# Moving the side work of a scan loop to other pairs, with the FFN gates two pairs apart

## What was changed

Side work goes to other slots on every engine. The four FFN gates stand at 39, 43, 47, 51 (before 35, 37, 39, 41), their matmuls at 37 to 49 (34 to 40). The second hidden FFN layer runs in three slots a tile and the last FFN matmul at 13 and 14 (16 and 17). The second half of the u projection goes from 10 and 11 to 18 and 19, behind the output projection in the same bank, and SiLU of u and z from 12 to 20; the B and C projection goes from 30 and 31 to 36 and 37; most of the rest moves by two to four slots. The second quarter of y is kept in the last tile of `fg`, which the last gate writes over. The core of the diff, with the new waits:

```diff
     def y_home(k):
-        return fo[:, :, :].rearrange("p j d -> p (j d)") if k == 1 else dd[:, 1, 0, :]
+        return fg[:, FK - 1, :] if k == 1 else dd[:, 1, 0, :]
...   TensorE: project_u, project_out, prepare, feed, feed_end
             elif k == 0:
-                pe.wait_ge(uz_read.sem, uz_read.at(s, hh))
+                pe.wait_ge(uz_read.sem, uz_read.at(s, 1))
+                pe.wait_ge(mo_read.sem, mo_read.at(s - 2))
...
-                    pe.wait_ge(uz_read.sem, uz_read.at(s + 2, NH))
+                    pe.wait_ge(uz_read.sem, uz_read.at(s + 2, 1))
...
-            if at in (10, 11):
-                project_u(s, 1, 2 * (at - 10))
+            if at in (18, 19):
+                project_u(s, 1, 2 * (at - 18))
...
-            if at == 24:
+            if at == 26:
                 project_x(s, b)
-            if at in (26, 28):
+            if at in (28, 30):
                 project_dt
-            if at in (30, 31):
+            if at in (36, 37):
                 project_bc
-            if at in (38, 40):
+            if at in (42, 44):
                 project_z
...
-            if at in (25, 27, 29, 31):
+            if at in (27, 29, 31, 33):
                 f_first
-            if at in (34, 36, 38, 40):
-                f_second(s, (at - 34) // 2)
-            if at in (43, 44, 47, 48, 51, 52, 55, 56):
+            if at in (37, 41, 45, 49):
+                f_second(s, (at - 37) // 4)
+            if at in (52, 53, 55, 56, 58, 59, 61, 62):
                 f_hidden1
...
-            if at in (0, 1, 4, 5, 8, 9, 12, 13):
+            if at in (0, 1, 3, 4, 6, 7, 9, 10):
                 f_hidden2
-            if at in (16, 17):
+            if at in (13, 14):
                 f_third
...   ScalarE: copy_y, prepare, finish, feed, feed_end
             elif k == 1:
-                act.wait_ge(sp_rest.sem, sp_rest.at(s + 1))
-                act.wait_ge(fo_added.sem, fo_added.at(s - 2))
+                act.wait_ge(f3_ready.sem, f3_ready.at(s - 2))
...
-            if at in (6, 12):
+            if at in (6, 20):
                 read_uz
-            if at == 12:
+            if at == 20:
                 silu_u; silu_z
-            if at in (27, 29):
+            if at in (29, 31):
                 read_dtp
-            if at == 29:
+            if at == 31:
                 softplus_exp; softplus_ln
-            if at == 32:
+            if at == 34:
+                softplus_kept(s)
+            if at == 38:
                 read_bc(s, b)
-                softplus_kept(s)
-            if at in (39, 41):
+            if at in (43, 45):
                 read_uz (z)
...
-            if at in (26, 28, 30, 32):
+            if at in (28, 30, 32, 34):
                 f_read (first)
-            if at == 32:
+            if at == 36:
                 f_activate (SiLU)
-            if at in (45, 49, 53, 57):
+            if at in (54, 57, 60, 63):
                 f_read (hidden 1)
-            if at == 57:
+            if at == 63:
                 f_activate (GELU)
-            if at in (2, 6, 10, 14):
+            if at in (2, 5, 8, 11):
                 f_read (hidden 2)
-            if at == 14:
+            if at == 11:
                 f_activate (GELU)
...   VectorE: f_gate, prepare, feed, mix_end
+            if m == FK - 1 and not last_step:
+                dve.wait_ge(y_merged.sem, y_merged.at(s + 1, 2))
...
-            if at == 35:
+            if at == 39:
                 softplus_mask(s, b)
-            if at in (35, 37, 39, 41):
-                f_gate(s, (at - 35) // 2)
+            if at in (39, 43, 47, 51):
+                f_gate(s, (at - 39) // 4, last_step)
-            if at == 16:
+            if at == 17:
                 mix_stats(s, b)
...   GpSimd
-            if at == 35:
+            if at == 40:
                 split_b(s, b)
-            if at == 37:
+            if at == 41:
                 dt_sum(s, b)
                 dt_times_u(s, b)
```

More of the change, by code:

```diff
@@ L545, in prepare @@
                 project_u(s, 0, 2 * (at - 4) + 1)
-            if at in (10, 11):
-                project_u(s, 1, 2 * (at - 10))
-                project_u(s, 1, 2 * (at - 10) + 1)
-            if at == 24:
+            if at in (18, 19):
+                project_u(s, 1, 2 * (at - 18))
+                project_u(s, 1, 2 * (at - 18) + 1)
+            if at == 26:
                 project_x(s, b)
-            if at in (26, 28):
-                project_dt(s, (at - 26) // 2)
-            if at in (30, 31):
-                project_bc(s, b, at - 30)
-            if at in (38, 40):
-                project_z(s, (at - 38) // 2)
+            if at in (28, 30):
+                project_dt(s, (at - 28) // 2)
+            if at in (36, 37):
+                project_bc(s, b, at - 36)
+            if at in (42, 44):
+                project_z(s, (at - 42) // 2)
         def sum_y(s, at):
@@ L570, in feed @@
         def feed(s, at):
-            if at == 23:
+            if at == 25:
                 f_turn(s)
-            if at in (25, 27, 29, 31):
-                f_first(s, (at - 25) // 2)
-            if at in (34, 36, 38, 40):
-                f_second(s, (at - 34) // 2)
-            if at in (43, 44, 47, 48, 51, 52, 55, 56):
-                m, k = divmod((43, 44, 47, 48, 51, 52, 55, 56).index(at), 2)
+            if at in (27, 29, 31, 33):
+                f_first(s, (at - 27) // 2)
+            if at in (37, 41, 45, 49):
+                f_second(s, (at - 37) // 4)
+            if at in (52, 53, 55, 56, 58, 59, 61, 62):
+                m, k = divmod(at - 52, 3)
                 f_hidden1(s, m, 2 * k)
@@ L582, in feed_end @@
         def feed_end(s, at):
-            if at in (0, 1, 4, 5, 8, 9, 12, 13):
-                m, k = divmod((0, 1, 4, 5, 8, 9, 12, 13).index(at), 2)
+            if at in (0, 1, 3, 4, 6, 7, 9, 10):
+                m, k = divmod(at, 3)
                 f_hidden2(s, m, 2 * k)
                 f_hidden2(s, m, 2 * k + 1)
-            if at in (16, 17):
-                f_third(s, at - 16)
+            if at in (13, 14):
+                f_third(s, at - 13)
         for at in range(NT):
@@ L688, in softplus_exp @@
             act.wait_ge(fo_added.sem, fo_added.at(s - 3))
-            act.wait_ge(y_merged.sem, y_merged.at(s - 2, 2))
             nc.scalar.activation(ex, z[:, b, :, :], ACT.Exp, scale=-1.0).then_inc(sp_exp.sem, 1)
@@ L761, in prepare @@
                 copy_turned(s)
-            if at in (6, 12):
-                read_uz(s, b, (at - 6) // 6)
-            if at == 12:
+            if at in (6, 20):
+                read_uz(s, b, at // 20)
+            if at == 20:
                 silu_u(s, b)
-            if at == 25:
+            if at == 27:
                 read_x(s)
-            if at in (27, 29):
-                read_dtp(s, b, (at - 27) // 2)
-            if at == 29:
+            if at in (29, 31):
+                read_dtp(s, b, (at - 29) // 2)
+            if at == 31:
                 softplus_exp(s, b)
                 softplus_ln(s, b)
-            if at == 32:
+            if at == 34:
+                softplus_kept(s)
+            if at == 38:
                 read_bc(s, b)
-                softplus_kept(s)
-            if at in (39, 41):
-                read_uz(s, b, NH + (at - 39) // 2)
+            if at in (43, 45):
+                read_uz(s, b, NH + (at - 43) // 2)
         def finish(s, b, at):
-            if at == 12:
+            if at == 20:
                 silu_z(s, b)
@@ L791, in feed @@
         def feed(s, at):
-            if at == 22:
+            if at == 24:
                 f_normalize(s)
-            if at == 24:
+            if at == 26:
                 f_copy(s)
-            if at in (26, 28, 30, 32):
-                f_read(f1_ready, f1_read, "w1_s", g2_gelu, s - 1, s, (at - 26) // 2)
-            if at == 32:
+            if at in (28, 30, 32, 34):
+                f_read(f1_ready, f1_read, "w1_s", g2_gelu, s - 1, s, (at - 28) // 2)
+            if at == 36:
                 f_activate(s, f1_read, f_silu, fr, ACT.Silu)
-            if at in (45, 49, 53, 57):
-                f_read(g1_ready, g1_read, "h1_s", f_gated, s, s, (at - 45) // 4)
-            if at == 57:
+            if at in (54, 57, 60, 63):
+                f_read(g1_ready, g1_read, "h1_s", f_gated, s, s, (at - 54) // 3)
+            if at == 63:
                 f_activate(s, g1_read, g1_gelu, fg, ACT.Gelu)
         def feed_end(s, at):
-            if at in (2, 6, 10, 14):
-                f_read(g2_ready, g2_read, "h2_s", g1_gelu, s, s, (at - 2) // 4)
-            if at == 14:
+            if at in (2, 5, 8, 11):
+                f_read(g2_ready, g2_read, "h2_s", g1_gelu, s, s, (at - 2) // 3)
+            if at == 11:
                 f_activate(s, g2_read, g2_gelu, fg, ACT.Gelu)
@@ L915, in f_stat, with f_gate @@
             stats(s, 2, lambda j: Xj(s, j), f_stats)
-        def f_gate(s, m):
+        def f_gate(s, m, last_step):
```

(34 more changed lines are left out.)

## What the kernel has to compute

```python
x = x + layernorm(mamba(layernorm(x)))
x = x + layernorm(ffn(layernorm(x)))
...
# mamba: xn = rmsnorm(x); u, z = split(xn @ in_proj.T); u = silu(conv4(u) + conv_b)
#   dt, B, C = split(u @ x_proj.T); dt = softplus(dt @ dt_proj.T + dt_b)
#   h[t] = exp(dt[t]*A) * h[t-1] + dt[t]*B[t]*u[t]   (256 channels x 32 states)
#   y[t] = sum over states of h[t]*C[t] + u*D;  out = x + (y*silu(z)) @ out_proj.T
# ffn: h = silu(x@w1.T*w1_s) * (x@w2.T*w2_s); h = gelu(h@h1.T*h1_s)
#   h = gelu(h@h2.T*h2_s); out = h@w3.T*w3_s
```

## The kernel as it stood

| | before |
|---|---|
| median of 3 runs | 4467.2 us |
| the profiled execution | 4480.94 us, span 4479.1 us |
| TensorE (matmuls) busy | 3565.7 us (80%) |
| VectorE busy | 3448.5 us (77%) |
| ScalarE busy | 2395.6 us (53%) |
| GpSimd busy | 2045.5 us (46%) |
| `drive`, VectorE, 512 of them | 1212 ns each, 620.4 us |
| `scan`, VectorE, 512 of them | 2287 ns each, 1170.7 us |
| one step of the first layer (start of the FFN output multiply, line 930, in two successive steps) | 1001.68 to 1144.17 us |

### One profiled run, no edit

One profiled execution on the slowest core, in us unless ns is written; L12 is line 12 of the kernel. 1 busy time (PEld: TensorE's weight loads), 2 busy tenths in 40 slices (PEclk: granted clock), 3 DMA queues, 4 the chain that ended last, 5 costly groups with the idle time before them and its releaser, 6 DMA issues. The chain is left out here.

```text
span 4479.1 us, 52898 instructions
## 1 busy us (share of the span) xinstructions
PE 3565.7 (80%) x12735; PEld 1346.5 (30%) x12839; DVE 3448.5 (77%) x5407; ACT 2395.6 (53%) x3659; POOL 2045.5 (46%) x1351
## 2 busy tenths in 40 slices
PE   3777767777767767677677589999999969999999
PEld 1222222222222222222222223333333324444444
DVE  2888888888888888888884288888888857766776
ACT  2665665656665666656663146666666633333333
POOL 2777777677777777677773112221222120000000
PEclk7888888888888888888877679898999879999999
DMA  3111111111111111111111111111111100000000
GB/s 113 55 47 60 61 50 44 51 58 57 43 47 58 62 48 47 48 57 58 44 51 37 73 58 58 42 46 58 57 43 44 58 29 3 5 7 5 5 7 7
DMA packets 104355, 201.78 MB, mean 45 GB/s; under 512 B 7406, under 2 KB 30846, under 8 KB 103710
## 3 DMA queue, kind: packets, MB, share of 16 engines
q1 hardware_dynamic: 104094, 199.50, 12.7%
HBM read 161.25 MB, written 37.29 MB: 44 GB/s over the span
## 5 line engine op out<-in xcount | busy, mean ns | idle before, releaser
L1059 POOL TENSOR_TENSOR state<-state,c_rep 128x1024 f32<-128x1024 f32 x512 | 1220.3, 2390 | 578.8 <-DVE state L909 548.5
L909 DVE TENSOR_TENSOR_SCAN state<-decay,p_drive 128x1024 f32<-128x1024 f32 x512 | 1170.7, 2287 | 73.7 <-DVE p_drive L901 46.7
L731 ACT ACTIVATE decay<-dt_rep,a_neg 128x511 f32<-128x511 f32 x1030 | 677.8, 712 | 458.0 <-DVE state L909 422.0
L1742 DVE TENSOR_REDUCE row_max<-p_scores 128x1 f32<-128x512 f32 x1088 | 686.3, 680 | 163.4 <-PE p_scores L1488 161.5
L1636 ACT ACTIVATE probs_T<-p_scores_T 128x512 f32<-128x512 f32 x1024 | 564.4, 597 | 346.3 <-PE p_scores_T L1506 341.8
L901 DVE TENSOR_TENSOR p_drive<-dtu_rep,p_drive 128x1024 f32<-128x1024 f32 x512 | 620.4, 1212 | 140.5 <-PE p_drive L444 88.1
L1488 PE MATMUL p_scores<-k_stack,q_stack 72*128 72x512 bf16 x1088 | 455.9, 431 | 31.6 <-DMA q_stack<-q_k_scratch 19.3
L1506 PE MATMUL p_scores_T<-q_stack,k_stack 75*128 75x512 bf16 x1024 | 417.7, 418 | 54.4 <-DMA q_stack<-minus_max_parts 42.8
L444 PE MATMUL p_drive<-b_parts,pick_b 128*128 128x512 bf16 x409 | 173.8, 433 | 318.3 <-DVE state L909 317.3
L2215 ACT ACTIVATE gated<-p_gate 128x512 f32<-128x512 f32 x272 | 162.4, 597 | 407.0 <-PE p_gate L2127 401.3
L2469 POOL TENSOR_SCALAR e_rstd<-e_mean_var 128x4 f32<-128x4 f32 x34 | 7.7, 228 | 776.8 <-DVE e_mean_var L2275 776.8
(11 more groups left out here) (237 smaller groups left out, 4938.3 us busy)
## 6 DMA issues: line engine op xcount, KB each, us to landing
c_rep<-c_scratch SPq DMA_DIRECT2D x136, 256.0 KB
dt_rep<-dt_scratch SPq DMA_DIRECT2D x132, 256.0 KB
dtu_rep<-dt_scratch SPq DMA_DIRECT2D x132, 256.0 KB
k_stack<-q_k_scratch SPq DMA_DIRECT2D x216, 96.0 KB
q_stack<-q_k_scratch SPq DMA_DIRECT2D x216, 96.0 KB
dt_scratch<-dt_dtu SPq DMA_DIRECT2D x34, 512.0 KB, 5.6
q_k_scratch<-q_k_parts SPq DMA_DIRECT2D x36, 384.0 KB, 2.8
w<-w_in SPq DMA_DIRECT2D x1, 4456.0 KB, 13.9
```

What stands on the lines that cost most here:

```text
L731: nc.scalar.activation(dA[:, i % RA, 1:], dt_rep[:, k % 2, i % 2, 1:], ACT.Exp, scale=a_neg[:, i:i + 1]).then_inc(decayed.sem, 1)
L909: nc.vector.tensor_tensor_scan(flat(pair(hs, j)), flat(pair(dA, j)), flat(p_dr[j % 2][:, :, :]), 0.0, ALU.mult, ALU.add).then_inc(scanned. ...
L1059: nc.gpsimd.tensor_tensor(pair(hs, j), pair(hs, j), crep[:, j % NG0, :].unsqueeze(1).broadcast_to([P, 2, T]), ALU.mult)\
L1742: nc.vector.tensor_reduce(mx[:, j, h:h + 1], p_s[i % 3][:, :], AX.X, ALU.max).then_inc(maxed.sem, 1)
```

## Measured

Run time went up by 1.5%.

The kernel became slower: 4533.65 us, median of 4 runs, against 4465.44 us before; the ratio of the means is 1.0149 (95% interval 1.0129 to 1.0168).

The account below looks back on a forecast made before the run. VectorE was taken to set the first layer's pace, about 127 us of a 142.5 us step its own, the rest waits. Terms: 95 + 10 - 15 = 90 us less, 4467 - 90 = 4377 us, range 4340 to 4425.

Parts of the forecast that it names:

- waits at the FFN gates: First layer, VectorE: 104.7 us of waiting over 16 steps; two pairs between gates were to remove about 95 us.
- wait at the FFN output: First layer: 51.5 us, from a matmul group held by GELU; moved 1.5 pairs earlier, about 10 us remain as gain.
- small new waits of TensorE: At the new bank order of u and the tighter hidden layers: some 15 us cost in all.
- longest spread wait: Spread of B behind the first FFN matmul's last tile, held by exp and ln on ScalarE (3.58 us): stays.
- opposite case: Tighter hidden layers hold TensorE beyond a pair; three more 3.6 us waits, 16 steps, 170 us: about 4535 us; slower 0.06.

## Looking back

### Why the prediction was wrong

**The main cause.** The FFN gates, two pairs apart, take the slots up to 51 (64 slots a step, two for each pair of a drive and a scan on VectorE), so the first hidden FFN layer ends at slot 62 and its GELU on ScalarE stands at 63, directly in front of the second hidden layer at slot 0. TensorE idled 3.78 us for this GELU, 56.8 us over the loop where it had not waited before. Then it ran eight passes in 6.33 us instead of 3.70, at a granted clock of 0.58, and the spreads of B behind them came late: VectorE waited 4.06 us at pair 2 of every second step, and its waits at pairs 2 to 6 rose from 8.6 to 76.2 us over the loop. With the gates, and the chain behind them, put back to one pair apart (GELU at 57) the kernel took 0.9931 of the time before, where the change takes 1.0149 of it. With the gates two pairs apart, but the second hidden layer and the last FFN matmul a pair later, it took 0.9956.

The forecast's terms beside what VectorE's timeline shows over the loop:

| term | forecast, us | measured, us |
|---|---|---|
| waits at the FFN gates | -95 | -88.8 |
| wait at the FFN output, less what comes at the output projection's reader and at pair 8 | -10 | +24.5 |
| small new waits of TensorE (spreads at pairs 2 to 6) | +15 | +67.6 |
| longest spread wait and its neighbours (pairs 14 to 18) | 0 | +21.2 |
| softplus mask on VectorE, 2.43 instead of 1.20 us, 16 times | not in it | +19.7 |
| drain behind the last scan | not in it | +11.2 |

**The step that failed: small new waits of TensorE at the tighter hidden layers, some 15 us.** The forecast gave no row for this term. It says nothing of the first GELU, which the moved chain puts at the step's last slot. That brought a wait for ScalarE's whole read, table load and GELU (3.9 us) into TensorE's program, with slow passes behind it. With matmuls that only filled this idle time the eight passes took 3.70 us, the wait at pair 2 fell from 4.06 to 1.25 us and the ratio from 1.0149 to 1.0100. The forecast's opposite case (hidden layers that hold TensorE beyond a pair, several spreads a step late, about 4535 us) is near in kind to what happened; it was given 6 in 100. That its time agrees with the 4533.65 us measured is luck: it took three waits of 3.6 us a step and the full gain elsewhere, where the runs show more and smaller waits, the mask and the drain.

**The gates: they were said to wait because each matmul needs the gate before it, one pair earlier.** The sum was about right, but it was not the spacing that brought it. Of 95 us expected the gates' waits gave 88.8 (104.7 to 15.9). But with the gates one pair apart, all other moves kept, they did not wait at all in the loop. What stood ahead of the fourth gate, which waits longest in this step (3.58 us), is in TensorE's timeline of before:

```profile
1055.73 2.08 PE L436 MATMUL p_pre<-rms_normed_T,w_z 128*128 128x512 f32 x2 [3.95 <-ACT z L659]
1057.60 1.91 PE L505 MATMUL p_ffn<-ffn_in_T,w 128*128 128x512 f32 x2
```

The gate's matmul (L505) stood in program order behind a z projection that waited 3.95 us for ScalarE. At the first gate the matmul was not the last to come: the SiLU on ScalarE ended at 1041.36 and the gate started at 1041.45. The change moved the z projection back by four slots (38 and 40 to 42 and 44) and took the B and C reads from ScalarE's queue ahead of the SiLU (32 to 38), as the forecast said of these reads. It also put each gate's matmul two slots ahead of its gate instead of one, and that stayed so with the gates one pair apart. Which of these moves did most was not tried.

**The FFN output: its wait was to move to the output projection's reader, 2 to 3 us a step, with half a microsecond at pair 8.** Right in kind, wrong in size: the 51.5 us went and 28.1 us came at the reader (1.8 us a step). But pair 8 waited 2.99 us a step, 47.9 in all, so a gain of 10 us became a loss of 24.5. TensorE's wait for the second GELU is not new (62.4 us before, 60.5 after). But the last matmul, moved from slot 16 to 13, now stands with the output projection and the spread of pair 8 behind its first half, which took 3.78 us at a clock of 0.50 instead of 1.95. With the last matmul alone a pair later both waits all but went and the ratio was 1.0024. With the second half of the u projection put back at slots 10 and 11, and both SiLUs at 12, its work fell into this GELU: the idle time in front of the matmul was 0.35 us instead of 3.79 and the ratio 1.0067.

**The longest spread wait was to stay.** Right for the longest: 4.41 us at pair 18 of the change, 4.11 us a pair earlier before. But pairs 14 to 18 together waited 21.2 us more; the cause stays open.

**The account.** The table sums to +55.4 us, against +56.2 us between the two profiled spans. Part of that closeness is chance: in the loop the rows make 44.2 us where the last scan ends 48.6 us later, and behind the drain 3.7 us come back. The drain was not in the forecast: TensorE waits 4.00 us for the first GELU there too, and the second hidden layer starts 4.45 us after the last scan ends, where before the change it started 1.04 us ahead of that end.

The Trainium skill, page "TensorE: Matmul & The Clock Gate", section "What's actually happening", states that TensorE runs at 1.2 GHz when idle or cold and otherwise at 2.4 GHz. The trace agrees on the two levels: granted 0.50 in the matmuls after the 3.79 us of idling, 1.00 in those of the same kind 7 us later.

### What to carry to other kernels

When steps of a chain are spread out in one place, look where the chain's last step lands, and leave each hand-off between engines room for its duration. Here read, table load and GELU are 3.9 us; one slot (half a pair, 1.75 us) was too little, and three slots took TensorE's wait from 56.8 to 7.0 us. Done for the hidden layer and the last matmul together, a pair of room was worth 1.9%. Before spreading, find out from the in-order engine's timeline what stands in front of the late instruction; a wait named after a matmul can be that of a neighbour ahead of it in the queue. Price the work after a wait at the clock that TensorE has after idling, and prefer to leave independent work in such a gap.

### What the runs showed of the hardware

Idling of 3.8 us cost TensorE more than itself: 6.33 - 3.70 = 2.6 us in the eight passes behind it (granted clock 0.58 against 1.00), and 3.78 - 1.95 = 1.8 us in the sixteen at the second place (0.50 against 1.00). How much of that reaches the time is another matter: filling the first gap brought 0.5%.

The softplus mask on VectorE takes 1.20 us in the trace of before (line 893, from 1038.67) and 2.44 us after the change, where it starts inside a GpSimd instruction. VectorE, then GpSimd, both after the change:

```profile
1066.94 2.44 DVE L893 SCALAR_TENSOR_TENSOR z<-dt_dtu,z 128x1024 f32<-128x1024 f32 x1
```

```profile
1065.95 2.35 POOL L1028 TENSOR_TENSOR layer_out<-layer_out,dt_dtu 128x1024 f32<-128x1024 f32 x1
1068.47 3.13 POOL L1033 TENSOR_TENSOR dt_dtu<-dt_dtu,layer_out 128x1024 f32<-128x1024 f32 x1 [0.17 <-POOL layer_out L1028]
```

The GpSimd instruction ends at 1068.30 and the mask 1.08 us later, about its own time; the next GpSimd instruction, which starts inside the mask, takes 3.13 us, where the same line of before takes 2.35. In the kernel before the mask came first, and the GpSimd instruction that started 0.16 us after it (1038.83) took 3.25 us, others of its line 2.35. The Trainium skill, page "SBUF — State Buffer", section "SBUF: two separate sides", says that a VectorE instruction with two SBUF inputs and a GpSimd instruction that reads SBUF take a shared port pair for their whole length, and the later one waits. The traces fit that in both orders; no run here moved the mask alone.
